# Pairwise tower, one core: four weight passes instead of five, the last 30 hidden inputs as pair products, and a different start

### What is the reference?

```python
e = stack([tbl_f[ids[:, f]] for f in range(39)], axis=1)      # 512 x 39 x 16
x0 = e; h = e                                                 # per sample: 39 x 16
for W, b in ((W0, b0), (W1, b1), (W2, b2)):                   # W0: 200x39x39, W1, W2: 200x39x200
    z = einsum('bfd,bgd,ofg->bod', x0, h, W) + b[None, :, None]
    h = relu(z)
    xs.append(h)
z = sum(concatenate(xs, axis=1), axis=2)                      # 512 x 600
h = concatenate([z, dense_ctx], axis=1)                       # 512 x 616
h = maximum(h @ W_top1 + b_top1, 0.0)
h = maximum(h @ W_top2 + b_top2, 0.0)
y = h @ W_top3
```

### What does the change do?

The hidden inputs are cut as 128 + 42 + 30. Inputs 0 to 127 keep three passes, a stack of three times 42 rows takes the place of the two stacks (one pass), and the last 30 inputs are multiplied with the 39 embeddings, in ten tiles of 117 pairs (`pairs` times `near_out`, then rounded and remaining parts), and contracted in ten pairs of matmuls (400 and 200 columns) into a bank of their own (`outer`), once for each chunk, at q 12 of the step before. The biases become a 118th row of the first tile. VectorE starts its two sums from the result (`zo_sb`). Per chunk GpSimd has a product and a remainder of 1,280 elements more, ScalarE two copies; `take_chunk` goes from GpSimd to ScalarE, to the end of its step; the loops of layer 1 on ScalarE and SyncE are unrolled. In the start the first two pair products are VectorE's, and both chunks' embeddings are stored before either is read back. The weights of a group need 126 staged rows once instead of 108 twice; the stacks of layer 2's weights are all split by VectorE.

```diff
-GH = GB // 2
-RS = GB + GH
+GS = 42
+RS = 3 * GS
+GO = O - GA - GS
+NO = GO // SH
+WROW = PR + 1
...
+        def product_out(eng, engine, n, u):
+            eng.wait_ge(pairs_in[u], uses(n, u, 64))
+            pair_products(engine, pairs, near_out, u, NO).then_inc(pair_done, 1)
+
+        def rest_out(eng, engine, n, u):
+            eng.wait_ge(po_hi_done, n + 1)
+            pair_rests(engine, po_lo, pairs, po_hi, u).then_inc(po_lo_done, 1)
...
-            def read_h(n, u):
+            def read_h(n, c, u):
                 z = zt_dram[n, :, :]
                 sp.dma_start(h_raw[:, u, 0, :], z[0:GA, :]).then_inc(h_in[u], 16)
-                sp.dma_start(h_raw[0:GB, u, 1:3, :], z[GA:O, :].unsqueeze(1).to_broadcast([GB, 2, P])).then_inc(h_in[u], 16)
-                sp.dma_start(h_raw[GB:RS, u, 1:3, :], z[GA:O, :].rearrange("(s p) n -> p s n", s=2)).then_inc(h_in[u], 16)
+                for j in range(3):
+                    sp.dma_start(h_raw[j * GS:(j + 1) * GS, u, 1, :], z[GA:GA + GS, :]).then_inc(h_in[u], 16)
+                sp.dma_start(near_out[0:PR, u, :], x0t_dram[c, 0:PR, :]).then_inc(pairs_in[u], 16)
+                for j in range(SH):
+                    row = z[GA + GS + j, :]
+                    every = bass.AP(tensor=row.tensor, offset=row.offset, ap=[[0, F], [SH * P, NO], [1, P]])
+                    sp.dma_start(pairs[j * F:(j + 1) * F, u, :, :], every).then_inc(pairs_in[u], 16)
...
@@ block.gpsimd
-            for c in range(-3, NCH - 1):
-                if c >= 0:
-                    hidden_lo(c + 1, (c + 1) % 2)
+            steps = 12
+            for c in range(NCH - 1):
+                hidden_lo(c + 1, (c + 1) % 2)
+                product_out(pool, nc.gpsimd, c + 1, (c + 1) % 2)
                 if c >= 1:
                     sum12(1, c - 1, c - 1)
...
-                    for f in range(per_chunk * d, min(per_chunk * (d + 1), F)):
+                    for f in range(F * d // steps, F * (d + 1) // steps):
                         gather(b, f)
+                rest_out(pool, nc.gpsimd, c + 1, (c + 1) % 2)
                 if has(c + 3):
-                    product(c + 3)
-                if c >= -2 and has(c + 2):
+                    product0(pool, nc.gpsimd, c + 3)
+                if has(c + 2):
                     sum0(c + 2)
                 if has(c + 3):
-                    product_lo(c + 3)
-                if c == -1:
-                    hidden_lo(0, 0)
-                if has(c + 4) and c + 4 >= 2:
-                    take_chunk(c + 4)
...
             def step2(c, u):
                 hidden_lo(NCH + c + 1, 1 - u)
-                sum12(2, c, NCH + c)
+                product_out(pool, nc.gpsimd, NCH + c + 1, 1 - u)
+                sum12(2, c - 1, NCH + c - 1)
+                rest_out(pool, nc.gpsimd, NCH + c + 1, 1 - u)
...
@@ block.scalar
+            def take_chunk(i):
+                b, d = i // D, i % D
+                if d == 0:
+                    act.wait_ge(gathered[b], 16 * F)
+                rows = gath[b % 2][:, :, d]
+                nc.scalar.activation(x0_all[:, i, 0:F], rows, ACT.Copy).then_inc(x0_row, 1)
+                nc.scalar.activation(x0_all[:, i, F:XE], rows[:, 0:XE - F], ACT.Copy).then_inc(x0_row, 1)
+                act.wait_ge(x0_row, 2 * i + 2)
+                wait(act, xa_turned, i - 1)
+                row = x0_all[:, i, :]
+                window = bass.AP(tensor=row.tensor, offset=row.offset, ap=[list(row.ap[0]), [1, SH], [1, F]])
+                nc.scalar.activation(x0w[:, i % 2, :].rearrange("p (j f) -> p j f", f=F), window, ACT.Copy).then_inc(x0_window, 1)
...
-            def step1(c, u):
+            def step1(c):
+                u = c % 2
                 hidden_hi(c + 1, 1 - u)
                 if has(c + 3):
                     take_near(c + 3, 1 - u)
+                pairs_hi(c + 1, 1 - u)
                 if has(c + 2):
+                    take_z0(c + 2)
                     relu0(c + 2)
                 if has(c + 3):
                     product_hi(c + 3, 1 - u)
-                if not isinstance(c, int):
-                    act.wait_ge(z1_turned, c)
+                take_zo(c + 1, 1 - u)
                 relu12(c)
+                if has(c + 4):
+                    take_chunk(c + 4)
...
             def step2(c, u):
                 hidden_hi(NCH + c + 1, 1 - u)
+                pairs_hi(NCH + c + 1, 1 - u)
+                take_zo(NCH + c + 1, 1 - u)
                 relu12(NCH + c)
...
@@ block.tensor
+            def outer(n):
+                pe.wait_ge(po_lo_done, n + 1)
+                wait(pe, zo_copied, n)
...
+                for t in range(NO):
+                    rows = WROW if t == 0 else PR
+                    nc.tensor.matmul(zo_ps[:, 0:2 * O], po_hi[0:rows, t, :], w_out[0:rows, t, :], start=t == 0, stop=False)
+                    lo = nc.tensor.matmul(zo_ps[:, 0:O], po_lo[0:rows, t, :], w_out[0:rows, t, 0:O], start=False, stop=t == NO - 1)
+                lo.then_inc(zo_mm, 1)
...
-                nc.tensor.matmul(y, hT[0:RS, u, 2, :], w_st[0:RS, 0, cols], start=False, stop=False)
-                nc.tensor.matmul(y, hT[0:RS, u, 3, :], w_st[0:RS, 1, cols], start=False, stop=True).then_inc(y_done, 1)
+                nc.tensor.matmul(y, hT[0:RS, u, 2, :], w_st[0:RS, cols], start=False, stop=True).then_inc(y_done, 1)
 
             def step1(c, u):
                 pe.wait_ge(hT_lo, 2 * c + 2)
                 for q in range(NY):
                     if q == 1 and has(c + 3):
                         turn_x0(c + 3, 1 - u)
-                    if q == 6 and has(c + 2):
+                    if q == 4 and isinstance(c, int) and c == 0:
+                        outer(0)
+                    if q == 5 and has(c + 2):
                         layer0(c + 2)
+                    if q == 12:
+                        outer(c + 1)
                     unit_half(c, u, ALONE, q, 0 if isinstance(c, int) and c == 0 else None)
```

More of the change, by code:

```diff
@@ L21 @@
 GA = 128
-GB = O - GA
-GH = GB // 2
-RS = GB + GH
+GS = 42
[3 more added lines that the diff above has]
+WROW = PR + 1
 NG = (F + 1) // 2
+OT = 4
+NOG = -(-NO // OT)
+NSEQ = NOG + NG
 NBANK = 4
@@ L72, in groups_before, with hi_before, loads_before @@
     return 2 * order.index((u, k))
-def stacks_by(engine, layer, g):
-    mine = [n for n in range(layer * NG + g + 1) if (n >= NG and n % 2 == 1) == (engine == "pool")]
-    return len(mine)
+def hi_before(s):
+    return min(s, NOG) + 2 * max(0, s - NOG)
+NHI = hi_before(NSEQ)
+def loads_before(n):
+    return sum(SH if 0 < m % NSEQ < NOG else 4 for m in range(n % NSLOT, n + 1, NSLOT))
 def dlrm_tower(nc, ids, tables, dense, w0_a, w0_b, w1, w2, b0, b1, b2, wt1, bt1, wt2, bt2, wt3, out):
@@ L121, in dlrm_tower @@
[L121 to L129, removed]
@@ L131, in h1T @@
-        def h1T(m):
-            first = at_h1 + m * B if m < 3 else at_xT + KT1 * B
-            return area[:, first:first + B]
+        w_st = sb("w_st", [P, F * O], f32r)
+        w_out = sb("w_out", [P, NO, 2 * O], f32r)
+        n_slot, n_gath, n_x0, n_near, n_far, n_out = 2 * 2 * O, F * D, NCH * XE, 2 * P, 2 * NT * P, 2 * NO * P
+        at_gath = 2 * n_slot
+        at_near = at_gath + 2 * n_gath
+        at_far = at_near + n_near
+        at_x0 = at_far + n_far
+        at_out = at_x0 + n_x0
@@ new lines, in dlrm_tower @@
+        area = sb("area", [P, at_out + n_out])
+        gath = [area[:, at_gath + n * n_gath:at_gath + (n + 1) * n_gath].rearrange("p (f d) -> p f d", d=D) for n in range(2)]
+        near = area[:, at_near:at_far].rearrange("p (u n) -> p u n", u=2)
+        far = area[:, at_far:at_x0].rearrange("p (u t n) -> p u t n", u=2, t=NT)
+        a_raw = area[:, at_far:at_far + NT * O]
+        x0_all = area[:, at_x0:at_out].rearrange("p (c f) -> p c f", f=XE)
+        pairs = area[:, at_out:at_out + n_out].rearrange("p (u t n) -> p u t n", u=2, t=NO)
@@ new lines, in slot, with stage_out @@
+        def slot(layer, s):
+            k = s % NSLOT
+            first = k * n_slot if k < 2 else (at_far if layer else at_x0 + D * XE) + (k - 2) * n_slot
+            return area[:, first:first + n_slot]
+        def stage(layer, g):
+            return slot(layer, NOG + g).rearrange("p (s n) -> p s n", s=2)
+        def stage_out(layer, k):
+            return slot(layer, k).rearrange("p (t o) -> p t o", o=O)
+        assert at_x0 + D * XE + 2 * n_slot <= at_out and at_far + 2 * n_slot <= at_x0
@@ new lines, in dlrm_tower @@
+        at_wt2 = KT1 * M1
+        assert at_wt2 + 4 * M2 <= at_x0 and KT1 * B <= n_x0 and 4 * B <= n_out
+        wt1_sb = area[:, 0:at_wt2].rearrange("p (t n) -> p t n", n=M1)
+        wt2_sb = area[:, at_wt2:at_wt2 + 4 * M2].rearrange("p (t n) -> p t n", n=M2)
+        xT = area[:, at_x0:at_x0 + KT1 * B].rearrange("p (t n) -> p t n", n=B)
+        h1T = area[:, at_out:at_out + 4 * B].rearrange("p (t n) -> p t n", n=B)
+        h2T = area[:, at_x0:at_x0 + 2 * B].rearrange("p (t n) -> p t n", n=B)
@@ L199, in dlrm_tower @@
```

(164 more changed lines are left out.)

222 lines of the change are left out of this document (123 added, 99 removed).

### Where does the old version spend its time?

One profiled execution on the slowest core, in us unless ns is written; L12 is line 12 of the kernel. 1 busy time (PEld: TensorE's weight loads), 2 busy tenths in 40 slices (PEclk: granted clock), 3 DMA queues, 4 the chain that ended last, 5 costly groups with the idle time before them and its releaser, 6 DMA issues.

```text
span 2555.5 us, 44562 instructions
## 1 busy us (share of the span) xinstructions
PE 2453.5 (96%) x11280; PEld 2083.0 (82%) x11280; DVE 2015.3 (79%) x5562; ACT 300.6 (12%) x798; POOL 737.9 (29%) x964
## 2 busy tenths in 40 slices
PE   0699999999999999999998999999999999999999
PEld 0588888888888888888886888888888888888885
DVE  5388777877778777787789888888888888888883
ACT  4111111111111111111114000000000000000001
POOL 7455434554345543333327000000000000000000
PEclk9999999999999999999999999999999999999999
DMA  7222112121121211111117000000000000000000
GB/s 200 54 45 46 46 45 50 44 46 45 45 50 44 47 44 45 49 43 46 43 43 199 17 11 8 11 8 11 11 8 11 8 11 11 8 11 8 11 6 1
DMA packets 260586, 95.16 MB, mean 37 GB/s; under 512 B 136047, under 2 KB 259936, under 8 KB 260553
## 3 DMA queue, kind: packets, MB, share of 16 engines
q1 hardware_dynamic: 255561, 93.51, 14.5%
q0 software_dynamic: 4992, 1.29, 0.6%
HBM read 75.55 MB, written 19.17 MB: 37 GB/s over the span
## 4 chain that ended last, share of the span: by engine, by line
PE 94%; POOL 2%; DVE 1%; issue 1%; DMA 1%; ACT 0%; SPq 0%; POOLq 0%; ACTq 0%
PE y_ps L819 18%; PE y_ps L822 18%; PE y_ps L820 18%; PE y_ps L823 18%; PE y_ps L821 17%; PE z_ps L806 3%; POOL area L417 2%; PE z_ps L807 2%; DVE w_st L279 1%; DVE acc L703 0%; PE top_ps L845 0%; PE xa_ps L795 0%; PE y_ps L898 0%; DMA area<-x_turned 0%; POOL area L440 0%
## 5 line engine op out<-in xcount | busy, mean ns | idle before, releaser
L703 DVE SCALAR_TENSOR_TENSOR acc<-y_ps,x,acc 128x200 f32<-128x200 f32 x4736 | 1734.8, 420 | 421.0 <-PE y_ps L823 387.6
L819 PE MATMUL y_ps<-w_hi,hT 128*128 128x500 f32 (+1 forms) x2048 | 798.8, 390 | 19.9 <-DVE acc L703 10.3
L822 PE MATMUL y_ps<-w_st,hT 108*128 108x500 f32 (+1 forms) x2048 | 788.1, 385 | 0.0
L820 PE MATMUL y_ps<-w_hi,hT 128*128 128x500 f32 (+1 forms) x2048 | 786.4, 384 | 0.0
L823 PE MATMUL y_ps<-w_st,hT 108*128 108x500 f32 (+1 forms) x2048 | 785.0, 383 | 0.0
L821 PE MATMUL y_ps<-w_lo,hT 128*128 128x500 f32 (+1 forms) x2048 | 784.6, 383 | 0.0
L819 PEld LDWEIGHTS y_ps<-w_hi,hT 128*128 128x128 f32 x2048 | 385.0, 188 | 90.5 <-DVE acc L703 13.6
L823 PEld LDWEIGHTS y_ps<-w_st,hT 108*128 108x128 f32 x2048 | 389.7, 190 | 69.2
L822 PEld LDWEIGHTS y_ps<-w_st,hT 108*128 108x128 f32 x2048 | 385.7, 188 | 70.7
L820 PEld LDWEIGHTS y_ps<-w_hi,hT 128*128 128x128 f32 x2048 | 390.5, 191 | 64.7
L821 PEld LDWEIGHTS y_ps<-w_lo,hT 128*128 128x128 f32 x2048 | 385.7, 188 | 70.2
(11 more groups left out here) (72 smaller groups left out, 834.1 us busy)
## 6 DMA issues: line engine op xcount, KB each, us to landing
area<-x_turned SPq DMA_DIRECT2D x64, 409.5 KB
z_turned<-z_turn SPq DMA_DIRECT2D x512, 28.0 KB, 1.5
h_raw<-z_turned SPq DMA_DIRECT2D x128, 72.0 KB
area<-w_dram SPq DMA_DIRECT2D x38, 225.0 KB
h_raw<-z_turned SPq DMA_DIRECT2D x128, 64.0 KB
area<-w_dram SPq DMA_DIRECT2D x38, 200.0 KB
h_raw<-z_turned SPq DMA_DIRECT2D x128, 36.0 KB
area<-w_dram SPq DMA_DIRECT2D x40, 112.5 KB
```

The lines of the kernel that those rows point to most:

```text
L703: nc.vector.scalar_tensor_tensor(out=to, in0=part, scalar=scale, in1=to if f else bias[:, layer, :], op0=ALU.mult, op1=ALU.add).then_inc(s ...
L819: nc.tensor.matmul(y, hT[:, u, 0, :], w_hi[:, cols], start=True, stop=False)
L820: nc.tensor.matmul(y, hT[:, u, 1, :], w_hi[:, cols], start=False, stop=False)
L822: nc.tensor.matmul(y, hT[0:RS, u, 2, :], w_st[0:RS, 0, cols], start=False, stop=False)
```

### What were the times without the change?

| | |
|---|---|
| time, median of 3 runs | 2559.08 us (2558.93 to 2561.39) |
| the profiled execution's own time | 2557.24 us |
| its span in the trace | 2555.5 us |
| TensorE busy | 2453.5 us, 96% |
| VectorE busy | 2015.3 us, 79% |
| ScalarE busy | 300.6 us, 12% |
| GpSimd busy | 737.9 us, 29% |
| share of TensorE in the chain that ended last | 94% |
| granted TensorE clock, mean | 0.999 |
| DMA, mean | 37 GB/s |

### What was predicted before the run?

The prediction took TensorE to bound both layers. From 2559 us it added 97 for layer 1 and took off 25 for layer 2 and 18 for start and change of weights: 2613, given as 2610, 8 times in 10 between 2565 and 2650.

### What happened to the run time?

Slower: a run takes 4.2% more time than it did.

The changed kernel took 2668.12 us (median of 4 runs, 2661.28 to 2669.60), the kernel before beside it 2560.23 us (2558.93 to 2562.29): 1.0416 times the time before, 95% interval 1.0403 to 1.0429. The forecast had the side right and the size wrong: +51 us were named, +108 us came, above the range.

What follows compares the result with a forecast made beforehand.

Steps and rivals of the forecast that it cites:

- the side: Whole kernel: slower by over 0.2%, chance 0.80; faster by over 0.2% had 0.15, within 0.2% had 0.05.
- TensorE bounds the steady steps: Both layers: 16 matmuls fewer (3.55 us) and ten pairs more (2.9 us) make a step 0.65 us shorter on TensorE alone.
- A step of layer 2: Layer 2: a step goes from 17.8 us to 17.3 to 17.4, in all -25 us.
- The small wait expected at q 12: Layer 2 step: GpSimd's remainder ends at 11.1 us, just after TensorE reaches q 12 at 10.9.
- the embeddings' window: Layer 1, q 1: TensorE waits from 0.9 to about 2.9 us for ScalarE's copies, 2.0 us per step; step about 21.3.
- GpSimd's chain: Layer 1, steps with gathers: it ends at 15.3 us, TensorE wants the outer products at 14.9; about 0.4 us in 36 steps.
- The start: Start of the kernel: fewer staged bytes and VectorE's products give 8 us back.
- The change of layers: Between layers 1 and 2: change of weights taken as even, with some gain of its fewer bytes, another 10 us.
- the other side: Layer 1: if the window's copies come ahead of TensorE's q 1, the 83 us saved stand: about 2475 us.

### Why the side was right and the size was not

The main cause of the slower kernel is in layer 1: work moved or added in front of TensorE's next need, in queues that run in order. TensorE turns the embeddings of a later chunk early in each step, and the copies it needs had been moved to ScalarE, behind a ReLU that waits for the end of the step before. And the added pair products put six microseconds on GpSimd ahead of the outer products, with up to four gathers between them. With the copies put ahead of that ReLU and the gathers put behind the remainder, nothing else changed, the kernel took 2529.0 us instead of 2668.1, and less than the 2559.4 of the kernel before. With the copies alone moved it took 2600.1 us, with the gathers alone 2630.4.

- That TensorE bounds the steady steps and that the new split of the 200 inputs gives it less work: right, with 0.65 us named for each step. A step of layer 2 was to go from 17.8 to 17.3 or 17.4 us and went from 17.77 to 17.33; that layer gave 25.5 us back between the 69th and 127th chunk, and 25 were named. The small wait expected at q 12 shows in every other step, where the starts there lie 0.48 us apart and not 0.22: in the step that began at 2011.15 us GpSimd's remainder ended after 11.0 us, with 11.1 named, and TensorE's passes reached q 12 after 10.9.
- That TensorE would stand for the embeddings' window at the second half of each step of layer 1: right in mechanism. It was sized at 2.0 us for each step and measured 1.65 us (99.2 us in 60 stands behind the start): the ReLU and the three copies, which overlap, ended 2.6 us into the step and not 2.9 (in the one that began at 598.17 us). A stand costs a little more than its length: the starts of the two matmuls around it lie 2.0 us apart, where 0.22 is usual, and with the copies moved a step without gathers was 1.8 us shorter (19.39 against 21.19 us, where 21.3 had been named).
- That GpSimd's chain would end after TensorE wants the outer products in steps with gathers: right in mechanism, too small in size. 0.4 us for each such step had been named, and they took 1.13 us more than the others; with the gathers out of the chain the time fell by 38 us (36 steps at 1.13 are 41). The chain was summed from the durations of its instructions and left out that the product waits for the added reads to land, 1.53 us in that same step and 74.6 us in all, before 52 of the 127 products, and that a sum over dimensions of 0.61 us stands between product and gathers. So the chain ended 16.95 us into the step and not 15.3. TensorE stood for it 20 times in layer 1, 24.0 us in all, and in six places there the clock fell to half behind a stand, which was not in the sum either.
- The start was to give 8 us and gave 2.4. By the trace, TensorE began its first weight pass 9.3 us earlier (84.8 against 94.1 us), but VectorE could begin its sums only when the first outer sums were copied out, at 95.1 us (96.7 before). No run tests this.
- The change of layers was taken as even or 10 us shorter and was 27.8 us longer. This step of the prediction failed outright: it counted fewer bytes of weights and did not follow the new waits through the two interleaved pairs of chunks. Their outer products stood at fixed places in TensorE's queue, ahead of the moment at which GpSimd had their operands ready: four waits of 5.6 to 7.5 us, 26.8 in all. With the same matmuls run on operands that lay ready, so that these four outer sums are missing from the result, the stretch fell by 12.5 us only, as other waits came in their place (for VectorE 25.1 us instead of 6.1). With layer 2's first weights asked for ahead of the hidden values, and two short ScalarE instructions taken out from behind the rounding, it fell by another 10.0. The last 5.3 us stay open.

Together: the terms of the forecast came to +54 us and the span grew by 112. Of the 58 between, the change of layers had 38, layer 1 19 and the start 6; layer 2 and the end gave 4 back.

The forecast also named what would bring the other side: the copies ahead of TensorE's turn, and then about 2475 us. The run with just that took 2600.1 us, as GpSimd's chain still held the steps with gathers. With the gathers moved too it took 2529.0: layer 1 and layer 2 then gave 25 us each and the start and the end 7, but the change of layers still cost 28.

The range was too narrow because the term for the change of layers had no row of its own: it was a guess of a sign with no wait followed.

### What carries over to other kernels?

When work moves between engines, ask for each moved instruction what now stands before it in its queue and what TensorE will want first after it. Here copies of 0.3 us and less, behind a ReLU that waits for the end of the step before, cost 1.8 us a step, while the matmuls saved were worth about 0.6 (19.93 us a step before, 19.31 in most steps without gathers once the copies were early). Two waits in one step hide each other: here the two moves alone gave 68 and 38 us and together 139, so undo suspects together as well as alone. Where steps are interleaved or layers change, follow the new waits there separately, and place a new product by the chain of work behind it.

### What did the runs show of the hardware?

TensorE's clock also fell behind stands of under 2 us. In one step of the changed kernel it had stood 1.61 us and, 14 us later, 1.92 us; 1.3 us after it had started again the granted clock went to the lower of its two levels, 1.2 GHz. Windows of the changed kernel:

```profile
600.00:616.00 16.00, 13.22 (x64) 11.20 (x65) 10.94 (x33) 3.37 (x10) 12.02 (x10) 1.00 0.34 69
...
616.46:619.87 3.41, 3.41 (x15) 3.39 (x14) 0.00 (x0) 0.95 (x1) 2.91 (x3) 0.50 0.18 53
```

In the second stretch TensorE was busy throughout, and a pair of outer matmuls took 0.55 us from start to start instead of 0.29. At the change of layers the granted clock was 0.87, 0.71 and 0.90 in three stretches of 40 us, which is 42 us at half clock (2 x 40 x (0.13 + 0.29 + 0.10)), at most 21 us lost, as part of it may fall where TensorE stood anyway; before, the clock was 0.98 over 70 us of the same place. The Trainium skill, TensorE: Matmul & The Clock Gate, in its part on the HAM clock gate, says that the clock has two levels and is set by how busy TensorE has been lately; the trace agrees, with 0.50 and 1.00 in these rows, and it shows that a wait can cost more than its own length. A regular stand of 1.6 us alone did not bring the clock down: with the gathers put late, where that stand was left and the one at q 12 was gone, it was granted in full. The length of a stand alone did not decide it: with only the copies moved, where TensorE stood once a step at q 12, the clock was 0.50 from 595.60 to 597.80 us, behind a stand of 2.92 us, and fell behind one of 1.95 us at 929.60, but was 1.00 from 301 to 309 us, around one of 2.26 us. With the gathers put late, 300 to 900 us:

```profile
300.00:900.00 600.00, 552.03 (x2796) 482.05 (x2795) 419.75 (x1245) 141.91 (x343) 407.92 (x293) 1.00 0.33 73
```

A product of 117 x 896 took 2.12 us on GpSimd (kernel before) and 1.09 us on VectorE (first chunk, after), 1.9 times. The Trainium skill, GPSIMD Engine Reference, in its section on performance versus the Vector engine, gives about twice; the trace agrees. The added pair work is 5.9 us a chunk on the slower of the two (2.96 and 2.98). In the start of the changed kernel the remainder of 117 x 896 took VectorE 1.09 us at 67.75, with GpSimd idle, and 2.73 us at 75.22, while GpSimd had a product of its own from 74.93 to 77.00 us: the two cases differ in that, and no run takes them apart.
